# Feed-forward's first rounding on ScalarE, one root by VectorE's reciprocal, and the raw weights' loads issued earlier

## What was changed

- `first_integers` moves from DVE to ACT, as two activations (Identity with scale and bias, both columns of 128 x 1, then Identity with bias). A semaphore k1_ready tells ACT that k1 is there, t1_ready lies between the two. In ACT's loop it stands behind `gelu(j)` and ahead of `second_copied(j-1)`. Ahead of the loop it stands for tiles 0 and 1 behind `squares(B - 1)`, and `roots(B - 1)` now precedes both `first_copied`.
- POOL's L844 is gone: r2 is made on DVE by a reciprocal of root2, in `second_factor`.
- SP issues the raw quarters 0 at b = 0 and 1, 2, 3 at b = 1, and the biases at b = 2 and 3.

```diff
                     for b in range(B):
                         for k in range(SPLIT_PIECES):
                             load_piece(sp, b + 1, k)
-                        if b in (0, 1):
-                            sp.dma_start(raw[b], A["w1T"][b * P:(b + 1) * P, :]).then_inc(raw_in, 16)
-                        if b in (2, 3):
-                            sp.dma_start(raw[b].rearrange("p (c f) -> p c f", c=NF0 // 2),
-                                         A["w2T"][(b - 2) * F0 // 2:(b - 1) * F0 // 2, :].rearrange("(c p) f -> p c f", p=P)).then_inc(raw_in, 16)
-                        if b == 4:
+                        for q in ((0,), (1, 2, 3))[b] if b < 2 else ():
+                            src = A[("w1T", "w2T")[q // 2]]
+                            if q < 2:
+                                sp.dma_start(raw[q], src[q * P:(q + 1) * P, :]).then_inc(raw_in, 16)
+                            else:
+                                sp.dma_start(raw[q].rearrange("p (c f) -> p c f", c=NF0 // 2),
+                                             src[(q - 2) * F0 // 2:(q - 1) * F0 // 2, :].rearrange("(c p) f -> p c f", p=P)).then_inc(raw_in, 16)
+                        if b == 2:
                             sp.dma_start(b1bc, A["b1"].partition_broadcast(P)).then_inc(bias_in, 16)
-                        if b == 5:
+                        if b == 3:
                             sp.dma_start(b2bc, A["b2"].partition_broadcast(P)).then_inc(bias_in, 16)
...
+                    def first_integers(i):
+                        act.wait_ge(k1_ready, i + 1)
+                        act.activation(xc[:, i % NXC], xc[:, i % NXC], ACT.Identity, bias=magic[:, 0:1], scale=col(k1, i)).then_inc(t1_ready, 1)
+                        act.wait_ge(t1_ready, i + 1)
+                        if i >= 2:
+                            act.wait_ge(tq_ready, i - 1)
+                        act.activation(qb[:, i % 2], xc[:, i % NXC], ACT.Identity, bias=magic[:, 1:2]).then_inc(q_ready, 1)
...
                     squares(B - 1)
+                    first_integers(0)
+                    first_integers(1)
+                    roots(B - 1)
                     first_copied(0)
                     first_copied(1)
-                    roots(B - 1)
                     for j in range(NT + 1):
                         if j < NT:
                             gelu(j)
+                        if j + 2 < NT:
+                            first_integers(j + 2)
...
                         pool.tensor_scalar(hb[:, v], hb[:, v], col(k2, i), MAGIC, ALU.mult, ALU.add).then_inc(t2_done, 1)
-                        pool.tensor_tensor(col(r2, i), col(ms, i), mhalf[:, 0:1], ALU.pow).then_inc(r2_ready, 1)
...
-                        chain(dve.reciprocal(col(k1, i), col(top1, i)))
+                        dve.reciprocal(col(k1, i), col(top1, i)).then_inc(k1_ready, 1)
                         chain(dve.tensor_scalar(col(s1, i), col(top1, i), rm1[:, i:i + 1], None, ALU.mult))
-
-                    def first_integers(i):
-                        if i >= 2:
-                            dve.wait_ge(tq_ready, i - 1)
-                        chain(dve.tensor_scalar(xc[:, i % NXC], xc[:, i % NXC], col(k1, i), MAGIC, ALU.mult, ALU.add))
-                        dve.tensor_scalar(qb[:, i % 2], xc[:, i % NXC], MAGIC, None, ALU.subtract).then_inc(q_ready, 1)
...
                     def second_factor(i):
-                        dve.wait_ge(r2_ready, i + 1)
+                        chain(dve.reciprocal(col(r2, i), col(root2, i)))
                         chain(dve.tensor_scalar(col(s2, i), col(top2, i), col(r2, i), mw[:, 1:2], ALU.mult, ALU.mult))
```

More of the change, by code:

```diff
@@ L488, in program @@
             vv_ready, rr_ready, xc_ready = sem("vv_ready"), sem("rr_ready"), sem("xc_ready")
-            q_ready, tq_ready, qt_ready, h_ready = sem("q_ready"), sem("tq_ready"), sem("qt_ready"), sem("h_ready")
-            hb_ready, g_ready, ssq_ready, r2_ready, k2_ready = sem("hb_ready"), sem("g_ready"), sem("ssq_ready"), sem("r2_ready"), sem("k2_ready")
+            t1_ready, q_ready, tq_ready, qt_ready, h_ready = sem("t1_ready"), sem("q_ready"), sem("tq_ready"), sem("qt_ready"), sem("h_ready")
+            hb_ready, g_ready, ssq_ready, k1_ready, k2_ready = sem("hb_ready"), sem("g_ready"), sem("ssq_ready"), sem("k1_ready"), sem("k2_ready")
             t2_done, q2_ready, tq2_ready, q2t_ready, root_ready, out_ready, y_done = (
@@ L1022, in _ @@
                     first_scale(0)
-                    first_integers(0)
                     row_stats(B - 3)
                     first_scale(1)
-                    first_integers(1)
                     refined(B - 1)
@@ L1040, in _ @@
                             first_scale(j + 2)
-                            first_integers(j + 2)
                         if 1 <= j <= NT:
```

## The program it belongs to

```
x = x + mLSTM(layernorm(x), ctx, ctx)          # 8 heads, gates, decay matrix
x = x + ffn(layernorm(x))                      # two quantized linear layers
x = x + linear_attention(layernorm(x), ctx, ctx)
x = x + mixture_of_experts(layernorm(x))       # 8 experts, top 2

def act_quant(x):      # one scale for a row
    scale = 127.0 / clip(max(abs(x), axis=-1), 1e-05)
    return clip(round(x * scale), -128, 127) / scale
def weight_quant(w):   # one scale for a matrix
    scale = 1.0 / clip(mean(abs(w)), 1e-05)
    return clip(round(w * scale), -1, 1) / scale
def bitlinear(x, w, b):
    return act_quant(rmsnorm(x)) @ weight_quant(w).T + b
ffn(x) = bitlinear(gelu(bitlinear(x, w1, b1)), w2, b2)   # 256 -> 1024 -> 256
```

## The kernel as it stood

| | |
|---|---|
| median of 3 runs | 691.76 us (685.53 to 692.74) |
| the profiled execution | 681.8 us, of which 680.0 us lie between its first and last instruction |
| DVE busy | 416.0 us (61%) |
| ACT busy | 288.1 us (42%) |
| POOL busy | 339.0 us (50%) |
| PE busy | 492.7 us (72%) |
| mean granted TensorE clock | 0.846 of 2.4 GHz |

### One profiled run, no edit

The page is one execution under the profiler, slowest core; times in us unless marked ns, Lnnn a source line. Parts: engine busy times, 40 slices in busy tenths (PEclk is TensorE's granted clock), DMA queues, the critical chain, the costliest instruction groups (busy, mean ns, idle before and its releaser), DMA issues. The chain is left out here.

```text
span 680.0 us, 13541 instructions
## 1 busy us (share of the span) xinstructions
PE 492.7 (72%) x4367; PEld 362.9 (53%) x4429; DVE 416.0 (61%) x1087; ACT 288.1 (42%) x720; POOL 339.0 (50%) x445
## 2 busy tenths in 40 slices
PE   2979939996766667624755531599999999999930
PEld 2837626672333333323644421488888888888710
DVE  4334726998999999557767754254455555455427
ACT  0334435863566665565444210254444444444400
POOL 3439654773777766842426576034443333343420
PEclk9989959987688788868657755599999999999975
DMA  7916231420111221020001013411111111111029
GB/s 257 140 64 202 94 108 37 128 79 1 61 63 64 78 77 64 31 62 19 31 24 62 32 64 118 147 42 49 48 51 53 54 52 49 48 48 33 26 71 330
DMA packets 51012, 52.04 MB, mean 77 GB/s; under 512 B 21792, under 2 KB 39456, under 8 KB 50816
## 3 DMA queue, kind: packets, MB, share of 16 engines
q1 hardware_dynamic: 43168, 36.93, 18.6%
q0 software_dynamic: 3408, 9.34, 3.9%
q10 hardware_dynamic: 4368, 4.90, 2.1%
HBM read 38.54 MB, written 12.62 MB: 75 GB/s over the span
## 5 line engine op out<-in xcount | busy, mean ns | idle before, releaser
L1660 ACT ACTIVATE region<-ehp,aux 128x128 f32<-128x128 f32 x312 | 89.0, 368 | 117.9 <-PE ehp L1603 117.7
L1675 POOL CAST vaug<-region 128x512 bf16<-128x512 f32 x78 | 48.4, 620 | 136.3 <-ACT region L1660 136.3
L1603 PE MATMUL ehp<-aux,w1hi 128*128 128x128 bf16 x1248 | 111.1, 221 | 0.5 <-issue 0.5
L1603 PE MATMUL ehp<-aux,w1lo 128*128 128x128 bf16 x624 | 108.8, 221 | 0.0
L1603 PEld LDWEIGHTS ehp<-aux,w1hi 128*128 x1248 | 99.0, 99 | 5.3 <-issue 0.7
L1616 PE MATMUL eyp<-w2pair,vaug 128*128 x275 | 93.3, 379 | 0.0
L1619 PE MATMUL eyp<-w2pair,vaug 128*128 x312 | 78.7, 273 | 1.9
L1719 DVE TENSOR_TENSOR aux<-eyp,wstage 128x256 f32<-128x256 f32 x39 | 16.6, 425 | 75.2 <-PE eyp L1616 75.2
L1603 PEld LDWEIGHTS ehp<-aux,w1lo 128*128 x624 | 61.8, 99 | 0.0
L1712 DVE TENSOR_TENSOR vaug<-region,vaug 128x512 bf16<-128x512 f32 x78 | 50.2, 683 | 1.0 <-POOL vaug L1675 1.0
L772 ACT ACTIVATE w2pair<-argp,w2pair 128x128 f32<-128x128 f32 x128 | 36.3, 369 | 27.1 <-PE argp L592 26.9
(11 more groups left out here) (270 smaller groups left out, 1122.2 us busy)
## 6 DMA issues: line engine op xcount, KB each, us to landing
wstage<-in_wall SPq DMA_DIRECT2D x64, 256.0 KB, 2.7
aux<-row_buf SPq DMA_DIRECT2D x39, 129.0 KB, 2.1
x_all<-in_x SPq DMA_DIRECT2D x4, 512.0 KB, 8.6
w2pair<-in_ctxT ACTq DMA_DIRECT2D x2, 1024.0 KB, 11.3
vaug<-in_ctx SPq DMA_DIRECT2D x16, 128.0 KB, 3.9
aux<-in_ctxT SPq DMA_DIRECT2D x8, 256.0 KB, 2.8
out_x<-x_all SPq DMA_DIRECT2D x8, 256.0 KB, 5.2
w2pair<-in_w1T SPq DMA_DIRECT2D x2, 512.0 KB, 4.7
```

What stands on the lines that cost most here:

```text
L1603: last = pe.matmul(hp[:, j % 2, f, :], w1(cc * NF + f, part), xT[:, j % 2, cc, xpart, :], start=(cc == 0 and n == 0), stop=(cc == NC - 1 a ...
L1660: last = act.activation(hf[:, j % 2, f * BLK:(f + 1) * BLK], hp[:, j % 2, f, :], ACT.Gelu, bias=b1T[:, bass.ds(e * NF + f, 1)])
L1675: pool.tensor_copy(hhi[:, j % 3, n], hf[:, j % 2, n]).then_inc(hi_done, 1)
```

## A guess before measuring

PE was taken to bound the mLSTM, apart from a load stall, and DVE the feed-forward. Gains of 15.2 and 9.7 us, together 24.9, off a 691.76 us median gave 666.9 us; range 661 to 672, 8 in 10 within 654 to 676.

## Measured

New time over old: 0.958, so faster.

| | before | changed |
|---|---|---|
| median, 4 runs each | 688.64 us (685.37 to 692.74) | 660.04 us (658.93 to 660.42) |
| ratio, with 95% interval | | 0.958 (0.951 to 0.965) |
| span of the profiled execution | 680.0 us | 658.6 us |

Faster by 28.6 us by the medians, and by 21.4 us between the two profiled executions. The forecast was 24.9 us by either measure, 666.9 us with a range of 654 to 676. The experiment on the feed-forward's part alone returns to the gap between the two measures.

What follows compares the result with a forecast made beforehand.

Steps and rivals of the forecast that it cites:

- The stall: mLSTM, ACT idle 12.57 us for the last raw quarter: earlier loads remove it whole, gaining 15.2 us over two batches.
- the term for the slow batch: mLSTM batch behind the stall, 14.67 us at clock 0.69: 3 us too long, also recovered without the idle time.
- Rival 4: Raw loads: issued earlier, they still land after 81.5 us and the stall stays; 682.1 us, chance 0.03.
- Rival 5: mLSTM: PE without its 12 us rest is held at 1.2 GHz, 17.3 us a batch; up to 703.5 us, chance 0.03.
- The race: Feed-forward: with L844 gone, DVE's L977 starts 0.04 us late, loses to POOL's first L222, 0.87 us more a tile.
- rival 1: Feed-forward: L977 wins against L222, POOL's root binds at 6.29 us a tile; 660.8 us, chance 0.20.
- rival 2: Feed-forward: no waiting between L977 and L222, or root sooner; ACT or DVE binds at 5.9; 656.9 us, chance 0.10.
- rival 3: Feed-forward: L977 waits for both L222, 7.93 us a tile, only the stall's gain stays; 680.3 us, chance 0.06.
- The strict form of the rule: Such DVE and POOL operations exclude each other; the first holds the shared ports for its whole length: 6.7 us a tile.
- The feed-forward's sum: Feed-forward tile falls to 6.73 us, bound by DVE; ten steps save 8.1 us, with the other steps 9.7 us together.
- what the root leaves, some 0.8 each: Feed-forward's three steps ahead of the ten: no L222 right behind L843, limited by POOL's root, 2.4 us saved together.
- The entry: Start of the feed-forward: DVE sheds two roundings, but PE's first product waits behind ACT's `roots`; between -1 and +1.3 us.

Runs made afterwards that it cites:

- e2_ffn: The changed kernel with the raw weights' loads put back where they were, so only the feed-forward's part: 676.54 us, ratio 0.986 to the kernel before.
- e9_pe_busy: The kernel before with 80 unused filler matmuls of 230 columns in PE's queue at the stall: 687.80 us in ten runs, ratio 0.996.
- e3_pow_back: The changed kernel with POOL's power for r2 back behind `scaled` and no reciprocal on DVE: 651.31 us.
- the second (30.0): The changed kernel unaltered, run again in a later job beside the kernel before: 656.66 us, ratio 0.958.

## Looking back

### Why the prediction was right, and where it was off

**The stall.** Forecast 15.2 us, two batches of 11.2 and 11.5 us. Between the profiled executions the two batches gave 37.90 - 21.92 = 16.0 us, as both came out at 10.96 us (the upper bound named): the weights' work there fits wholly between PE's steps. By the median it is worth 21.8 us. The step that was off is the term for the slow batch: it took the 3 us of low clock behind the stall from one execution, and that spell varies (3 us there, some 9 in e2_ffn and e9_pe_busy). The prediction noted that the profiled execution lay 10 us under the median and took it as an offset that the change leaves alone. It seems to have been in part the very thing that the change removes. A small slip has no effect: the last quarter's issue and the 4.7 us give 94.3 us, not 94.1. Rivals 4 and 5 are out by the rows of the changed kernel: no wait ahead of the first `magnitudes`, and clock 1.00 in the batches of its table. Rival 5's price for a batch wholly at the low level, 17.3 us, was a little short; the one in e2_ffn took 18.55.

**The race.** Forecast: L977's counterpart loses to L222 and ends 1.60 us after `scaled`, about 1.55 us long, from a race that L968 had lost to L222 by the same 0.04 to 0.05 us. Measured: it ends 1.67 us after `scaled` (202.51 against 200.84) and takes 1.64. The tile was forecast at 6.73 us and took 6.68, and in e3_pow_back, where DVE wins, at 6.29 and took 6.29. Rivals 1 to 3 are out in the changed kernel: 1.64 us in every ordinary tile, never 0.69 or 2.8. That the measured 660.04 us lie so near rival 1's 660.8 is chance. The strict form of the rule that the prediction took from the Trainium skill ("SBUF — State Buffer", Who interferes with whom) and set against L977's rows is not borne out by the starts in the record: there the power on one column stands 0.08 us ahead of VectorE's operation and doesn't hold it up (0.69 us behind L858).

**The feed-forward's sum.** Forecast 9.7 us, found 9.1 - 0.8 = 8.3. The ten ordinary tiles gave 8.5 (8.1 forecast) and the tail -0.8 (-0.9). The step that failed is "what the root leaves, some 0.8 each" for the first three: together they gave 0.4, not 2.4. DVE's timeline and POOL's L222 show the larger part of why:

```profile
159.43 1.05 DVE L959 TENSOR_SCALAR aux<-mv 128x2 f32<-128x2 f32 x1
160.39 1.20 DVE L960 TENSOR_SCALAR aux<-mv 128x2 f32<-128x2 f32 x1
...
167.52 0.80 DVE L964 TENSOR_SCALAR aux<-aux 128x8 f32<-128x8 f32 x1
168.24 1.20 DVE L965 TENSOR_SCALAR aux<-rr,aux 128x8 f32<-128x8 f32 x1
```
```profile
159.30 2.26 POOL L222 TENSOR_TENSOR w2pair<-wstage,w2pair 128x512 bf16<-128x512 f32 x2
```

These are operations on 2 and 8 columns of the row statistics and the scale tables. They used to lie clear of L222, at 0.16 to 0.23 us each; with L844 gone L222 came 0.6 us sooner after `second_integers` and met them: 1.9 us in one tile and 1.6 in the next. With the power back (e3_pow_back) they are free again, and the three steps save 1.6 us instead of 0.4. I had asked this question of L977 alone, not of every such operation behind it. The other 0.8 us are missing even there: DVE waits 1.58 and 1.19 us for POOL's root2 in these two tiles, so the root left less than the 0.8 us a step that I gave it.

**ScalarE.** The first activation took 0.60 us (forecast 0.58), the second 0.51 (0.50). ACT has 0.35 us of idle twice in a tile and binds nothing, as forecast.

**The entry**, put at nothing, gave 0.6 us: from the first exponentials to `hidden(0)` 16.6 us, less the batches' 16.0.

In all, the forecast sum of 24.9 us holds two errors of opposite sign: against the medians 6.6 us too little for the stall, and by the traces 1.4 too much for the feed-forward. That leaves 5.2 us, against 3.7 in the first comparison (28.6 us) and 5.1 in the second (30.0). The time forecast, 666.9 us, is off by 6.9, because it also started from a median of 691.76 us for the kernel before, which is 688.64 with the fourth run.

### What to carry to other kernels

Before work is taken off GpSimd, ask what it stood between: a short instruction behind the one that VectorE waits for can be what lets VectorE's next operation go ahead, and without it the next large GpSimd operation costs VectorE nearly its whole length. Here that instruction was always a power on a few columns; others were not tried. A race that the trace already shows at another place, with the distance in time beside it, prices such a step better than the instruction's own history. And a long stall of TensorE should be priced by several executions: the wait is in the trace, the spell at the low clock behind it differs from one execution to the next.

### What the runs showed of the hardware

- A VectorE TENSOR_SCALAR (fp32 input, 1024 columns, SBUF to SBUF) whose record starts 0.07 to 0.09 us after that of a GpSimd operation of 256 or more columns waits for that one's end: 1.64 us instead of 0.69 behind L222, 1.21 behind `bias`, 14.20 behind a memset of 13.75. Behind GpSimd's power on one column (0.80 us in the record) or on 8 (1.64 us), ahead by 0.06 to 0.08 us, it does not wait. Where such a wait ends, it still needs 0.54 to 0.56 us.
- VectorE's TENSOR_SCALAR on 2 or 8 columns waits too (0.16 to 0.23 us free, 0.80 to 1.20 us beside L222), while one on one column went unhindered beside L222 in the same trace (L974, 0.21 us), and so did the RECIPROCAL on 8 columns (L963, 0.20 us).
- After an idle piece of 11.7 us, and after one of 3.9 us, TensorE went on at 1.2 GHz. It came back to 2.4 GHz after about 9 us of work in one execution (before) and after more than 20 us in two others (e2_ffn, e9_pe_busy), in which it was busy without a break.
